# A four-stage graph network on one core: more gathered columns by SP's and ACT's queues, addressed by bytes from a stored table

**Profiler page.** One profiled execution on the slowest core, in us unless ns is written; L12 is line 12 of the kernel. 1 busy time (PEld: TensorE's weight loads), 2 busy tenths in 40 slices (PEclk: granted clock), 3 DMA queues, 4 the chain that ended last, 5 costly groups with the idle time before them and its releaser, 6 DMA issues. The chain is left out here.

```text
span 9265.8 us, 124035 instructions
## 1 busy us (share of the span) xinstructions
PE 2695.0 (29%) x14951; PEld 1890.7 (20%) x14951; DVE 4906.0 (53%) x13853; ACT 937.6 (10%) x1712; POOL 6804.5 (73%) x7109
## 2 busy tenths in 40 slices
PE   5533221001000000000199400000135666666661
PEld 4422111001000000000033100000023444444441
DVE  9999664222233333333512222222258999899984
ACT  5300000000000000000277300000010000000000
POOL 7777777777777777776677777777757777777764
PEclk9999999996555555555599755555567777777775
DMA  1244333351232222222356422222234444434431
GB/s 47 68 137 135 111 111 111 118 176 59 50 80 71 71 68 71 68 70 60 110 209 228 145 64 55 64 55 55 59 92 151 142 142 140 136 130 138 134 111 55
DMA packets 406783, 948.87 MB, mean 102 GB/s; under 512 B 182998, under 2 KB 203671, under 8 KB 378676
## 3 DMA queue, kind: packets, MB, share of 16 engines
q0 software_dynamic: 227200, 240.97, 13.6%
q1 hardware_dynamic: 91160, 357.93, 10.3%
q10 hardware_dynamic: 87710, 343.96, 9.9%
HBM read 503.61 MB, written 438.68 MB: 102 GB/s over the span
## 5 line engine op out<-in xcount | busy, mean ns | idle before, releaser
L655 POOL DMA_INDIRECT edges_rows<-table,edges_idx x3250 | 3076.1, 946 | 994.8 <-issue 994.5
L298 POOL DMA_INDIRECT edges_rows<-x,edges_src x1623 | 1531.4, 944 | 521.8 <-issue 494.9
L298 POOL DMA_INDIRECT first_rows<-table,first_src x1309 | 1256.0, 959 | 400.9 <-issue 399.0
L311 DVE TENSOR_TENSOR_SCAN edges_rows<-edges_keep,edges_rows 128x64 f32<-128x64 f32 x1600 | 386.2, 329 | 1578.8 <-DMA edges_rows<-x,edges_src 1578.8
L742 DVE TENSOR_TENSOR_SCAN edges_at<-edges_factors,edges_at 128x64 f32<-128x64 f32 x3432 | 845.3, 332 | 0.0
L311 DVE TENSOR_TENSOR_SCAN first_rows<-first_flags,first_rows 128x64 f32<-128x64 f32 x1600 | 385.8, 327 | 594.0 <-issue 546.4
L1194 DVE TENSOR_TENSOR edges_delta<-edges_rows,edges_at 128x256 f32<-128x256 f32 x26 | 11.1, 427 | 1241.2 <-DMA edges_rows<-table,edges_idx 1241.2
L1255 PE MATMUL edges_score<-edges_w_edge,edges_attr 128*128 128x32 f32 x416 | 93.9, 402 | 1930.9 <-DMA edges_attr<-in_e 1930.9
L157 PE MATMUL first_count<-first_oh_lo,first_oh_hi 128*98 128x128 bf16 x3328 | 404.2, 315 | 809.9 <-DVE first_oh_lo L131 809.9
L857 PE MATMUL carry_ps<-g_ident,carry_both 128*68 128x128 f32 (+1 forms) x10 | 3.0, 421 | 2042.9 <-DVE carry_rpk L803 2042.9
L1844 PE MATMUL edges_turned<-g_ident,edges_rows 128*128 128x128 f32 x1664 | 483.9, 380 | 311.5 <-DMA edges_rows<-table,edges_idx 221.2
(11 more groups left out here) (299 smaller groups left out, 6051.9 us busy)
## 6 DMA issues: line engine op xcount, KB each, us to landing
run_softmax<-edges_run SPq DMA_DIRECT2D x52, 2304.0 KB
at_dst<-first_zeros ACTq DMA_DIRECT2D x26, 4224.0 KB
edges_at<-at_dst ACTq DMA_DIRECT2D x26, 4224.0 KB
edges_rows<-table SPq DMA_DIRECT2D x3328, 0.3 KB
edges_rows<-table ACTq DMA_DIRECT2D x3328, 0.3 KB
edges_attr<-in_e ACTq DMA_DIRECT2D x26, 2048.0 KB
weight<-edges_weight ACTq DMA_DIRECT2D x26, 2048.0 KB
edges_weight<-weight SPq DMA_DIRECT2D x26, 2048.0 KB
```

Of the source, the lines that this page charges most:

```text
L298: pool.indirect_dma_start(out=rows[:, k, u, :], out_offset=None, in_=table, in_offset=bass.IndirectOffsetOnAxis(ap=src[:, ch * STEP + u:ch ...
L311: last = nc.vector.tensor_tensor_scan(out=line, data0=keep, data1=line, initial=rows[:, (ch - 1) % ring, STEP - 1, f:f + 1] if ch else 0.0 ...
L655: pool.indirect_dma_start(out=rows[:, slot, u, 0:width], out_offset=None, in_=table, in_offset=bass.IndirectOffsetOnAxis(ap=idx[:, slot, u ...
```

**Timings so far.**

| | before |
|---|---|
| median of three runs | 9265.57 us (9264.4 to 9266.26) |
| the profiled execution | 9267.57 us, span 9265.8 us |
| Pool busy | 6804.5 us, 73% |
| VectorE busy | 4906.0 us, 53% |
| TensorE matmul busy | 2695.0 us, 29% |
| ACT busy | 937.6 us, 10% |

**Computes.**

```python
x = _layernorm(x + _L0_gnn_ref(x, src, dst))     # sum of h[src] / sqrt(deg_out * deg_in)
x = _layernorm(x + _L1_gnn_ref(...))              # attention: softmax by dst, sum of h[src] * attn
x = _layernorm(x + _L2_gnn_ref(...))              # relu(batchnorm((x + sum of x[src]) @ W + b))
x = _layernorm(x + _L3_gnn_ref(...))              # edge network w = MLP(edge_attr_64); tp = (msg_src[src] + msg_dst[dst]) * e * w
                                                  # kv = tp @ W_kv; softmax by dst of q[dst].k, sum of v * alpha
```

**Change tried.** Of each chunk, the last columns now go to SP, the ones before them to ACT, and the rest to Pool. Counted over the 26 chunks, SP and ACT together fetch 49 columns in stage one (35 before), 62 in stage two (52), 56 in stage three (41) and 58 in stage four (26, all by SP): 225 in place of 154. In every fourth chunk SP fetches two columns, in every sixth of stages one and two ACT does. A prologue multiplies the row numbers by 256 and by 336 and stores both tables; SP and ACT load byte offsets from them and address the table as a flat run of bytes. In stages three and four ACT fetches 16 rows after each of the eight steps of a chunk. The loops over chunks on SP, ACT, Pool, TensorE and VectorE in stages two and four, and ACT's in stage three, are written out.

```diff
-NEAR, NEAR3 = 10, 9
-LOADS = 32
+NEAR = 10
+SLOTS = 4
+LOADS, PIECE = 32, 16
...
-        self.near = m.sb("near", [1, 4, P], U32)
+        self.near = m.sb("near", [1, 2, 2, 2 * P], U32)
+        self.offset = m.sb("offset", [SLOTS * CHUNKS, 2, P], U32)
...
-def near_column(eng, kind, nc, number, out, table, sem):
-    for q in range(0, P, LOADS):
-        _, at = nc.values_load_multi_w_load_instructions(number[:, q:q + LOADS], engines=[kind], min_val=0,
-                                                         max_val=NPAD - 1, skip_runtime_bounds_check_because=IN_RANGE)
-        for k in range(LOADS):
-            eng.dma_start(out[q + k:q + k + 1, :], table[ds(at[k], 1), :]).then_inc(sem, 16)
+def number_row(ch, k):
+    return (SLOTS * ch + k) * P
+def by_sp(stage, ch):
+    if ch == CHUNKS - 1 and stage in (1, 3):
+        return 0
+    if stage == 1 and ch < RAW:
+        return 1 + (ch == RAW - 1)
+    return 1 + (ch % 4 == 3)
+def by_act(stage, ch):
+    if ch == CHUNKS - 1 and stage in (1, 3) or stage == 1 and ch < NEAR:
+        return 0
+    return 1 + (ch % 6 == 5 and stage < 3)
+def by_pool(stage, ch):
+    return STEP - by_sp(stage, ch) - by_act(stage, ch)
+def so_far(by, stage, ch, ring):
+    return sum(by(stage, n) for n in range(ch % ring, ch + 1, ring))
+def near_rows(eng, kind, nc, number, out, table, sem, first, count):
+    width = out.shape[1]
+    flat = table.rearrange("n f -> (n f)").bitcast(U8)
+    rows = out.bitcast(U8)
+    _, at = nc.values_load_multi_w_load_instructions(number[:, first:first + count], engines=[kind], min_val=0,
+                                                     max_val=(NPAD - 1) * 4 * width, skip_runtime_bounds_check_because=IN_RANGE)
+    for k in range(count):
+        eng.dma_start(rows[first + k:first + k + 1, :], flat[ds(at[k], 4 * width)].unsqueeze(0)).then_inc(sem, 16)
 def sp_column(sp, nc, number, out, table, sem):
-    near_column(sp, mybir.EngineType.SP, nc, number, out, table, sem)
+    for first in range(0, P, LOADS):
+        near_rows(sp, mybir.EngineType.SP, nc, number, out, table, sem, first, LOADS)
+def act_rows(act, nc, number, out, table, sem, first, count):
+    near_rows(act, mybir.EngineType.Activation, nc, number, out, table, sem, first, count)
 def act_column(act, nc, number, out, table, sem):
-    near_column(act, mybir.EngineType.Activation, nc, number, out, table, sem)
-def columns_before(ch, ring, first, last):
-    return sum(first <= n < last for n in range(ch % ring, ch + 1, ring))
...
+            sp.dma_start(t.offset[:, 1, :], io["near"]).then_inc(s_number, 16)
+            sp.wait_ge(s_offset, 2)
+            for n, name in enumerate(("offset_sum", "offset_softmax")):
+                sp.dma_start(dram[name].rearrange("(n p) -> n p", p=P), t.offset[:, n, :]).then_inc(s_offsets, 16)
+            sp.wait_ge(s_offsets, 32)
+            def load_near(n):
+                if n < CHUNKS - 1:
+                    sp.dma_start(t.near[:, 0, n % 2, :], dram["offset_sum"][number_row(n, 0):number_row(n, 2)].unsqueeze(0)
+                                 ).then_inc(s_near[n % 2], 16)
+            def fetch_near(n):
+                k = n % RING
+                sp.wait_ge(s_near[n % 2], 16 * (n // 2 + 1))
+                for i in range(by_sp(1, n)):
+                    sp_column(sp, nc, t.near[:, 0, n % 2, i * P:(i + 1) * P], rows[:, k, STEP - 1 - i, :],
+                              io["x"] if n < RAW else dram["table0"], s_by_sp[k])
+                load_near(n + 2)
+            for n in (0, 1):
+                load_near(n)
+            for n in range(RAW):
+                fetch_near(n)
...
-                if n < CHUNKS - 1:
-                    sp.dma_start(t.near[:, n % 2, :], io["near"][:, n * P:(n + 1) * P]).then_inc(s_near[n % 2], 16)
-            for n in (RAW, RAW + 1):
-                load_near(n)
             sp.wait_ge(s_store, 16 * PARTS)
             def fetch(ch):
                 n = ch + RING - 2
                 if RAW <= n < CHUNKS - 1:
-                    k = n % RING
-                    sp.wait_ge(s_near[n % 2], 16 * ((n - RAW) // 2 + 1))
                     if n >= RING:
-                        sp.wait_ge(s_out[k], 16 * (n // RING))
+                        sp.wait_ge(s_out[n % RING], 16 * (n // RING))
                         sp.wait_ge(s_scan, n - RING + 2)
-                    sp_column(sp, nc, t.near[:, n % 2, :], rows[:, k, STEP - 1, :], dram["table0"], s_by_sp[k])
-                    load_near(n + 2)
...
-                cols = STEP - (RAW <= ch < CHUNKS - 1) - (NEAR <= ch < CHUNKS - 1)
-                gather_ring(pool, ch, RING, rows, io["x"] if ch < RAW else dram["table0"], t.src, cols, s_rows, s_tail)
+                gather_ring(pool, ch, RING, rows, io["x"] if ch < RAW else dram["table0"], t.src, by_pool(1, ch), s_rows, s_tail)
...
+            nc.vector.tensor_single_scalar(t.offset[:, 0, :], t.offset[:, 1, :], 8, ALU.logical_shift_left).then_inc(s_offset, 1)
+            dve.wait_ge(s_offset, 1)
+            nc.vector.tensor_scalar(t.offset[:, 1, :], t.offset[:, 1, :], float(4 * ATT), None, ALU.mult).then_inc(s_offset, 1)
...
                     act.wait_ge(s_scan, n - RING + 2)
-                    act_column(act, nc, t.near[:, 2 + n % 2, :], rows[:, n % RING, STEP - 2, :], dram["table0"], s_by_act[n % RING])
+                    for i in range(by_act(1, n)):
+                        act_column(act, nc, t.near[:, 1, n % 2, i * P:(i + 1) * P],
+                                   rows[:, n % RING, STEP - by_sp(1, n) - 1 - i, :], dram["table0"], s_by_act[n % RING])
                     load_near(n + 2)
...
             sp.wait_ge(s_near, 16)
             def fetch(ch):
@@ -687,7 +746,8 @@
                     if n >= RING3:
                         sp.wait_ge(s_out[k], 16 * (n // RING3))
                         sp.wait_ge(s_scan, n - RING3 + 2)
-                    sp_column(sp, nc, near[:, n * P:(n + 1) * P], rows[:, k, STEP - 1, :], table, s_by_sp[k])
+                    for i in range(by_sp(3, n)):
+                        sp_column(sp, nc, near[:, number_row(n, i):number_row(n, i + 1)], rows[:, k, STEP - 1 - i, :], table, s_by_sp[k])
             for ch in range(1 - RING3, 0):
...
         @block.scalar
         def _(act):
-            work["act"](act)
             act.wait_ge(s_near, 16)
-            for n in range(NEAR3, CHUNKS - 1):
-                act.wait_ge(s_out[n % RING3], 16 * (n // RING3))
-                act.wait_ge(s_scan, n - RING3 + 2)
-                act_column(act, nc, near[:, (CHUNKS + n) * P:(CHUNKS + n + 1) * P], rows[:, n % RING3, STEP - 2, :], table,
-                           s_by_act[n % RING3])
+            def start(n):
+                if n < CHUNKS - 1 and n >= RING3:
+                    act.wait_ge(s_out[n % RING3], 16 * (n // RING3))
+                    act.wait_ge(s_scan, n - RING3 + 2)
+            def fetch(n, piece):
+                if n < CHUNKS - 1:
+                    act_rows(act, nc, near[:, number_row(n, by_sp(3, n)):number_row(n, by_sp(3, n) + 1)],
+                             rows[:, n % RING3, STEP - by_sp(3, n) - 1, :], table, s_by_act[n % RING3], piece * PIECE, PIECE)
+            work["act"](act, start, fetch)
         @block.tensor
         def _(pe):
@@ -1074,13 +1136,10 @@
...
-def every_chunk(eng, body):
-    with eng.Fori(0, CHUNKS // 2 - 1) as c:
-        for h in range(2):
-            body(c, h, False)
-    for h in range(2):
-        body(CHUNKS // 2 - 1, h, True)
+def every_chunk(body):
+    for ch in range(CHUNKS):
+        body(ch // 2, ch % 2, ch >= CHUNKS - 2)
...
-        with dve.Fori(0, 2) as k:
-            for u in range(HDIM // 2):
-                scan(nc, run, data, factor, head * HDIM + k * (HDIM // 2) + u, SROW, data.shape[2],
-                     ALU.mult, ALU.add)
+        for u in range(HDIM):
...
+            def fetch(ch, h):
+                for i in range(by_sp(2, ch)):
+                    sp_column(sp, nc, near[:, number_row(ch, i):number_row(ch, i + 1)], rows[:, h, STEP - 1 - i, :], dram["table1"], s_by_sp[h])
             for h in range(2):
-                sp_column(sp, nc, near[:, h * P:(h + 1) * P], rows[:, h, STEP - 1, :], dram["table1"], s_by_sp[h])
+                fetch(h, h)
...
                                     in_offset=bass.IndirectOffsetOnAxis(ap=g["dst0"][:, :], axis=0)
                                     ).then_inc(s_start, 16)
-            with pool.Fori(0, CHUNKS // 2) as c:
-                for h in range(2):
-                    pool.wait_ge(s_idx[h], (c + 1) * 16)
-                    pool.sem_inc(s_pass, 1)
-                    pool.wait_ge(s_scan, 2 * c + h + 1)
-                    pool.sem_inc(s_pass, 1)
-                    gather_chunk(pool, nc, h, dram["table1"], idx, rows, ATT, STEP - 2, s_rows[h])
+            for ch in range(CHUNKS):
+                c, h = ch // 2, ch % 2
+                pool.wait_ge(s_idx[h], (c + 1) * 16)
+                pool.wait_ge(s_scan, ch + 1)
...
```

(142 more changed lines are left out.)

70 lines of the change are left out of this document (24 added, 46 removed).

**Outcome.** Slower: a run takes 1.2% more time than it did.

The changed kernel takes 9378.37 us (9377.0 to 9382.0, four runs) against 9265.92 us: ratio 1.0123, 95% interval 1.0107 to 1.0139. It is 112 us slower, and 188 us over the forecast.

What follows compares the result with a forecast made beforehand. The prediction took Pool to bound the kernel where the change acts, at 1.25 us a column: 9265.6 - 89 (71 columns moved) + 15 (given back in stage four) = about 9191 us. It predicted 9190 us, between 9165 and 9290.

Steps and rivals of the forecast that it cites:

- Pool bounds the kernel, 1.25 us a column: All stages: each column leaving Pool takes 1.25 us off the end; 71 more columns moved save 89 us.
- A row needs about 0.36 us with byte offsets: SP's and ACT's row fetches: less register arithmetic cuts a row from 0.47 us to an estimated 0.36 us.
- The rival, a row that stays at 0.47 us: Stage four: SP's turn grows to 94 us against 78.8, ending near 9612 us; chance of any slower end 0.19.
- SP's mean turn fits Pool's turn, and ACT fits: Stage four: SP's mean turn is 1.25 x 46 + 19 = 77 us, just Pool's own; ACT keeps up too.
- 15 us given back in stage four for ACT's rows between the copies: Stage four: ACT's 16 rows between copies that free TensorE's banks cost some 15 us, VectorE being tight.

**Why the prediction was wrong.**

**Main cause.** The change is 112 us slower because the second columns of SP and the added work of ACT meet in the two stages that have only two buffers. There they make Pool wait 195 us for source numbers (the row numbers of its gathers) that SP loads behind its own rows, against 89 us that the moved columns save. With one column each for SP and ACT in those two stages, and all else as changed, the kernel took 9203.1 us, 63 us less than before.

**Pool bounds the kernel, 1.25 us a column: right.** Pool's pace did not change. The part of the program with stage three became 19.0 us shorter for 15 columns moved (18.8 forecast). Stage one gave 8.0 us of its 17.5, since Pool waited 11.8 us for one scan there (1.8 before).

**A row needs about 0.36 us with byte offsets: nearly right.** It came to 0.38 us (48.8 us for 128 rows; 0.47 before). The rival, a row that stays at 0.47 us, did not happen, and the kernel became slower in another way. But the forecast had set SP's mean turn at 77 us, with nothing to spare against Pool's 77, and with the measured 48.8 us a column the same sum gives 80 us, which over 26 chunks would be some 78 us in stage four. That sum is not the cause as it stands, because the 19 us that it adds for the rest of SP's turn shrink: with half of ACT's rows, SP got through the same five columns of four turns in 314.6 us, 78.7 us a turn. Whether SP's second columns would fit a Pool at 77 us a turn, no run shows.

**SP's mean turn fits Pool's turn, and ACT fits: this step failed.** The forecast took a mean over four turns, and it took SP and ACT one by one. With two buffers no engine works more than a turn or so ahead, so a turn of two columns (100 to 108 us on SP's queue, against 77 us of Pool) must be made good by the others at once. With ACT's share of the two stages undone and SP's second columns kept, the kernel took 9226.9 us, and these columns lost some 10 us, in stage four. With SP's second columns dropped and ACT's share kept, it took 9213.1 us, and ACT's second columns lost some 12 us, in stage two. With both they collide, in two ways.

*Stage two, 77 us.* A second column of ACT, and a little later one of SP. The trace of the changed kernel (timelines of ACT's queue, ACT, SP's queue and Pool):

```profile
2733.99 106.84 ACTq L314 DMA_DIRECT2D edges_rows<-table  x256
2846.54 0.39 ACT L1298 ACTIVATE edges_grows<-edges_delta 128x256 f32<-128x256 f32 x1 [114.64 <-DVE edges_delta L1270]
...
2761.78 48.72 SPq L314 DMA_DIRECT2D edges_rows<-table  x128
2869.22 0.36 SPq L1203 DMA_DIRECT2D run_softmax<-edges_run  x1
...
2877.62 100.29 SPq L314 DMA_DIRECT2D edges_rows<-table  x256
...
2978.37 0.42 SPq L1205 DMA_DIRECT2D edges_idx<-in_src  x1
...
2986.34 0.94 POOL L714 DMA_INDIRECT edges_rows<-table,edges_idx  x1 [31.16 <-DMA edges_idx<-in_src]
```

ACT's 256 rows end at 2840.8 and hold up that chunk's scores and scan, so SP, done at 2810.5, stands until 2869.2. Then it issues two columns ahead of Pool's next numbers, and Pool waits 31.2 us. When those numbers lay in four buffers and came two chunks earlier, stage two fell from 2139.5 to 2065.7 us with every column where the change put it: the wait for the numbers is most of the loss. Some 20 us stay, as Pool waits 59.5 us for SP at that stage's end, against 36.9 us with one column each.

*Stage four, 65 us.* Here ACT fetches 16 rows after each of the eight copies that free TensorE's banks, and its copies can start only when SP's store of the sums two chunks back and SP's byte offsets have come. Both stand behind SP's two columns. SP in turn now waits, before it loads them, for ACT's copies of an earlier chunk (83 us in all in stage four); the change added this wait, and no run takes it out. ACT and Pool in the changed kernel, after the 107.5 us of SP's rows that end at 7641.3:

```profile
7606.23 0.63 ACT L1907 ACTIVATE edges_delta<-edges_delta 128x512 f32<-128x512 f32 x1 [11.62 <-DVE edges_delta L1851]
7649.46 0.60 ACT L1898 ACTIVATE edges_run<-edges_values 128x512 f32<-128x512 f32 x1 [42.60 <-DMA edges_near<-offset_sum]
...
7656.15 0.60 ACT L1898 ACTIVATE edges_run<-edges_values 128x512 f32<-128x512 f32 x1 [6.09 <-issue]
...
7697.61 0.60 ACT L1898 ACTIVATE edges_run<-edges_values 128x512 f32<-128x512 f32 x1 [6.16 <-issue]
...
7649.70 0.94 POOL L714 DMA_INDIRECT edges_rows<-table,edges_idx  x1 [16.72 <-DMA edges_idx<-in_src]
```

ACT's copies start 42.6 us late, and then come one in 6.9 us, 16 rows behind each. How little of the delay is made good is seen from ACT's first copies of four chunks, in the kernel where Pool's numbers and the byte offsets lie in four buffers and come early:

```profile
7483.03 0.60 ACT L1910 ACTIVATE edges_run<-edges_values 128x512 f32<-128x512 f32 x1 [12.21 <-PE edges_values L1962]
...
7597.40 0.60 ACT L1910 ACTIVATE edges_run<-edges_values 128x512 f32<-128x512 f32 x1 [51.97 <-DMA run_softmax<-edges_run]
...
7665.19 0.60 ACT L1910 ACTIVATE edges_run<-edges_values 128x512 f32<-128x512 f32 x1 [11.23 <-PE edges_values L1962]
...
7737.52 0.60 ACT L1910 ACTIVATE edges_run<-edges_values 128x512 f32<-128x512 f32 x1 [12.18 <-PE edges_values L1962]
...
7812.49 0.60 ACT L1910 ACTIVATE edges_run<-edges_values 128x512 f32<-128x512 f32 x1 [12.00 <-PE edges_values L1962]
```

Turns of 114, 68, 72 and 75 us: 329.5 us for four, where Pool needs 308. One long turn costs nearly 40 us over Pool's 77, and the three that follow win back some 16. With 8 rows behind each copy, and the other 64 rows given to Pool, stage four fell from 2171.8 to 2109.8 us, as with ACT's column wholly undone (2109.8 us), although SP's rows were the same. In both, Pool has 26 gathers more than in the changed kernel, which cannot have shortened the stage; ACT's work did it. The copies' wait behind a long turn of SP, 42.6 us above, was 24.1 us at the same place with half of ACT's rows:

```profile
7623.86 0.60 ACT L1902 ACTIVATE edges_run<-edges_values 128x512 f32<-128x512 f32 x1 [24.09 <-DMA edges_near<-offset_sum]
```

From the chunk before that wait on, ACT's first copies came 89, 71, 74 and 79 us apart, in place of 107, 69, 72 and 76 us in the changed kernel. So the turns behind the long one are no shorter than with all of ACT's rows; the long one itself is. How the lighter work of ACT shortens it, no run isolates.

**15 us given back in stage four for ACT's rows between the copies: right in kind, wrong in what triggers it.** With single columns these rows cost next to nothing (stage four 2077.3 us, 30 us under before, of 32.5 us that Pool saves there); together with turns of two columns they undid the gain of 32 columns and 65 us more.

**What only moved the wait.** Early numbers for Pool, then early byte offsets, then the store ahead of SP's second column left stage four at 2213.0, 2191.1 and 2194.1 us. The wait went from numbers to offsets, to the store, to the rows of the second column. The last two kernels also made SP's own rows dearer: five columns of four turns held its queue for 295 and 286 us, in place of 254 us in the changed kernel, out of some 330 us. So SP's queue was nearly full there, and these runs do not tell a long turn from a full queue. My own first explanation, that the order of SP's queue was the whole cause, held for most of stage two only. That the last wait is for the second column's rows is read from the times of issue; the trace names no releaser for it.

**What to carry to other kernels.**

With two buffers, test the longest turn and not the mean one, and ask of each engine how much room it has left to make a delay good; two extras that each cost some 10 us can be dear together. Look at what stands in program order behind extra work on a queue: here another engine's numbers, offsets and stores. A wait that moves to the next gate when one gate is opened early says that the order is not the whole cause: the turn is too long, or the queue too full.

**What the runs showed of the hardware.**

Stored byte offsets and flat byte addresses made the issue of 256-byte rows cheaper on SP's queue: 128 rows took 48.8 us in place of 59.9 us in stage four, and 53.0 us in place of 67.4 us in stage one, where SP's loop was written out before as well. The Trainium skill, on its page "DMA: Bandwidth & Descriptors", section "Issuing engines are not separate DMA queues", says that starting DMAs from several engines saves only the time a sequencer takes to start them, usually small beside the transfer. That this time can be shared out is what the runs show too: with one column each for SP and ACT in stages two and four, the kernel took 63 us less than before. For rows of 256 bytes it is not small, 48.8 us of a turn of 77 us; how long the transfer itself takes, no run here shows.

The time to issue rows is not a constant. With the offsets at hand early, SP issued its 256 rows right behind the load of a chunk's weights, and they took longer than in the changed kernel, where SP first waited about 12 us for the offsets and then took 107.49 us (SP's queue, stage four, the kernel with Pool's numbers and the byte offsets in four buffers):

```profile
7460.06 0.33 SPq L1717 DMA_DIRECT2D edges_weight<-weight  x1
7462.59 126.25 SPq L314 DMA_DIRECT2D edges_rows<-table  x256
```

So part of the wait saved came back in the issue of the rows. No run isolated why.
